# A first stage worked through by chunks of ten tiles, and early loads for a later sum

## The edit

In `front` the statistics are taken by chunks of ten tiles: those of chunk 0 before the loop, those of chunks 1 to 4 between the tiles, two tiles of x a turn. The roots are taken by chunk. Of the 16 counts on VectorE two stay ahead of the loop, of the 34 on ScalarE eight; the others stand between the tiles. The plan is made in turn 30, the scaling of `w_qkv` and the mean squares in turn 35, the stores and loads of the plan's rows in turns 34 and 38. The weight loads for the fold go ahead of x, those of `w_qkv` behind it; the 16 small loads of the attention vectors become one, of a matrix laid out on the host. The loop over the tiles is written out in full (`straight=NT`). In `softmax_numerators` SyncE loads the first four quads of rows for the sums, and the memset of the sums' accumulator is split between VectorE and GpSimd.

```diff
+UPFRONT = 8
+PLAN_AT = NT - COUNTED - UPFRONT + 4
...
+            sp.dma_start(w_rows[:], ...).then_inc(fold_in, 16)
+            sp.dma_start(att[:], io["att"].rearrange("(c p) n -> p c n", p=P)).then_inc(fold_in, 16)
             for n in range(CH):
                 sp.dma_start(x_all[:, n * CT:(n + 1) * CT, :], ...).then_inc(x_in[n], 16)
-            sp.dma_start(w_rows[:], ...).then_inc(weights_in, 16)
...
+                if n == 0:
+                    for k in range(KC):
+                        sp.dma_start(heads(k)[:, :, 1:HD + 1], ...).then_inc(heads_in, 16)
...
-            for h in range(HEADS):
-                for j, a in enumerate((io["a_dst"], io["a_src"])):
-                    sp.dma_start(att[rows, ...], ...).then_inc(att_in, 16)
...
-            pipeline(sp, NT, [(0, store_xn), (1, store_xT), (2, store_h)], R)
+            pipeline(sp, NT, [(0, store_xn), (1, store_xT), (2, store_h), (0, store_steps)], R, straight=NT)
...
-            pool.wait_ge(var_ready, 1)
-            G.tensor_tensor(rstd, half, c.minus_half[:].broadcast_to([P, NT]), ALU.pow)
+            for n in range(CH):
+                pool.wait_ge(var_ready, n + 1)
+                G.tensor_tensor(rstd[:, chunk(n)], half[:, chunk(n)], ..., ALU.pow).then_inc(rstd_ready, 1)
...
+            def between(t, s, i):
+                if t < COUNTED - 2:
+                    count_below(t + 2)
+                for n in range(1, CH):
+                    at = t - 8 * (n - 1) - (n // 4)
+                    if 0 <= at < CT // 2:
+                        stats_of(n * CT + 2 * at, n * CT + 2 * at + 2)
+                    if at == CT // 2:
+                        variance(n)
+                if t == PLAN_AT:
+                    make_plan()
+                if t == PLAN_AT + 5:
+                    mean_squares()
+                    scale_qkv()
...
-            pipeline(dve, NT, [(0, normalise), (3, keep_rows_here)], R)
+            stats_of(0, CT)
+            variance(0)
+            for b in range(2):
+                count_below(b)
+            fold_weights()
+            pipeline(dve, NT, [(0, normalise), (3, keep_rows_here), (0, between)], R, straight=NT)
...
+            for b in range(COUNTED, COUNTED + UPFRONT):
+                count_sign(b)
...
-            pipeline(act, NT, [(1, copy_xT), (2, copy_h)], R)
+            pipeline(act, NT, [(1, copy_xT), (2, copy_h), (0, count_between)], R, straight=NT)
...
 def softmax_numerators(...)
+        @block.sync
+        def _(sp):
+            for q in range(RING):
+                load_rows(nc, sp, q, q, mtab, tile_row, msg, rows_in)
...
 def sum_messages(...)
+            nc.gpsimd.memset(acc[:, half:, 0:HX], 0.0).then_inc(zeroed, 1)
...
-            V.memset(blank[:], 0.0).then_inc(zeroed, 1)
-            V.memset(acc[:, :, 0:HX], 0.0).then_inc(zeroed, 1)
+            V.memset(blank[:], 0.0).then_inc(blank_ready, 1)
+            V.memset(acc[:, 0:half, 0:HX], 0.0).then_inc(zeroed, 1)
```

More of the change, by code:

```diff
@@ L224, in front @@
         mean, rstd, half, var = (pieces.take(NT) for _ in range(4))
-        counts_at = pieces.at
         all_i, all_blocks = pieces.take(ET, I32), pieces.take(ET // 2, BF16)
         below, signs = (pieces.take(ET, BF16).rearrange("p (j n) -> p j n", j=2) for _ in range(2))
-        after_counts = Pieces(spare[:, counts_at:pieces.at])
         middle, part, count = (small.take(NT) for _ in range(3))
@@ L239, in front @@
         xn = sb("xn", [P, R, D])
-        xT, hrow = (after_counts.take(R * n).rearrange("p (s n) -> p s n", s=R) for n in (D, HX))
-        reached = after_counts.take(SG * 2 * B).rearrange("p (g j n) -> p g j n", g=SG, j=2)
-        loaded, weights_in, att_zero, att_in = sem("loaded"), sem("weights_in"), sem("att_zero"), sem("att_in")
+        xT, hrow = (other.take(R * n).rearrange("p (s n) -> p s n", s=R) for n in (D, HX))
+        reached = other.take(SG * 2 * B).rearrange("p (g j n) -> p g j n", g=SG, j=2)
+        loaded, fold_in, heads_in, qkv_in = sem("loaded"), sem("fold_in"), sem("heads_in"), sem("qkv_in")
         x_in = [sem(f"x_in{n}") for n in range(CH)]
@@ L246, in front @@
         folded, wall_ready = sem("folded"), sem("wall_ready")
+        stats_ready = sem("x_stats_ready")
         blocks_cast, counted, signed, summed = sem("blocks_cast"), sem("counted"), sem("signed"), sem("summed")
@@ L254, in front @@
         xn_out, xT_out, h_out = ([sem(f"{n}_out{s}") for s in range(R)] for n in ("xn", "xT", "h"))
+        chunk = lambda n: slice(n * CT, (n + 1) * CT)
         block = ctx.enter_context(nc.Block())
@@ L267, in _ @@
             sp.dma_start(ew, io["edge_w"]).then_inc(loaded, 16)
+            sp.dma_start(w_rows[:], io["W"].rearrange("(c p) k -> p c k", p=P)).then_inc(fold_in, 16)
+            sp.dma_start(att[:], io["att"].rearrange("(c p) n -> p c n", p=P)).then_inc(fold_in, 16)
             x = io["x"]
@@ L271, in _ @@
                              x[n * CT * P:(n + 1) * CT * P, :].rearrange("(t p) d -> p t d", p=P)).then_inc(x_in[n], 16)
[L272 to L276, removed]
+                if n == 0:
+                    for k in range(KC):
+                        sp.dma_start(heads(k)[:, :, 1:HD + 1],
+                                     io["WT"][k * P:(k + 1) * P, :].rearrange("p (h d) -> p h d", h=HEADS)
+                                     ).then_inc(heads_in, 16)
             qkv = io["w_qkv"].rearrange("(c p) n -> p c n", p=P)
-            sp.dma_start(wall[:, :, COL_QK:COL_QK + 2 * D], qkv[:, :, 0:2 * D]).then_inc(weights_in, 16)
-            sp.dma_start(wall[:, :, COL_V:COL_V + D], qkv[:, :, 2 * D:3 * D]).then_inc(weights_in, 16)
+            sp.dma_start(wall[:, :, COL_QK:COL_QK + 2 * D], qkv[:, :, 0:2 * D]).then_inc(qkv_in, 16)
+            sp.dma_start(wall[:, :, COL_V:COL_V + D], qkv[:, :, 2 * D:3 * D]).then_inc(qkv_in, 16)
+            sp.dma_start(norm1[:], io["w_norm1"].rearrange("(c p) -> p c", p=P),
+                         allow_slow_non_contiguous=True).then_inc(qkv_in, 16)
             sp.dma_start(src_i, io["src"].rearrange("(j p) e -> p j e", p=SRC_ROWS)).then_inc(src_in, 16)
-            sp.dma_start(norm1[:], io["w_norm1"].rearrange("(c p) -> p c", p=P),
-                         allow_slow_non_contiguous=True).then_inc(weights_in, 16)
-            sp.wait_ge(att_zero, 1)
-            for h in range(HEADS):
-                rows = slice(HD * h % P, HD * h % P + HD)
-                for j, a in enumerate((io["a_dst"], io["a_src"])):
-                    sp.dma_start(att[rows, HD * h // P, j * HEADS + h:j * HEADS + h + 1],
-                                 a[h, :].rearrange("(d o) -> d o", o=1),
-                                 allow_slow_non_contiguous=True).then_inc(att_in, 16)
             sp.wait_ge(ew_ready, 3)
@@ L294, in _ @@
                     sp.dma_start(wparts[row:row + 4, :], ew_parts[:, j, :]).then_inc(wparts_in, 16)
[L295 to L300, removed]
             def store_xn(t, s, i):
@@ L312, in store_h, with store_steps @@
                 sp.dma_start(htab[bass.ds(t * P, P), :], hrow[:, s, :]).then_inc(h_out[s], 16)
-            pipeline(sp, NT, [(0, store_xn), (1, store_xT), (2, store_h)], R)
-            sp.wait_ge(stored, 32)
-            sp.dma_start(block_row[:], steps[0:1, :]).then_inc(stored, 16)
-            sp.dma_start(tile_row[:], steps[1:2, :]).then_inc(stored, 16)
+            def store_steps(t, s, i):
+                if t == PLAN_AT + 4:
+                    sp.wait_ge(blocks_ready, 1)
+                    sp.dma_start(steps[0:1, :].rearrange("o (g p) -> p (o g)", p=P), block_i[:],
+                                 allow_slow_non_contiguous=True).then_inc(stored, 16)
+                    sp.wait_ge(tiles_ready, 1)
+                    sp.dma_start(steps[1:2, :].rearrange("o (g p) -> p (o g)", p=P), tiles_i[:, :, 0],
+                                 allow_slow_non_contiguous=True).then_inc(stored, 16)
+                if t == PLAN_AT + 8:
+                    sp.wait_ge(stored, 32)
+                    sp.dma_start(block_row[:], steps[0:1, :]).then_inc(stored, 16)
+                    sp.dma_start(tile_row[:], steps[1:2, :]).then_inc(stored, 16)
+            pipeline(sp, NT, [(0, store_xn), (1, store_xT), (2, store_h), (0, store_steps)], R, straight=NT)
             for s in range(R):
@@ L334, in _ @@
             G.tensor_scalar(middle, middle, -0.5, None, ALU.add).then_inc(middle_ready, 1)
-            pool.wait_ge(var_ready, 1)
-            G.tensor_tensor(rstd, half, c.minus_half[:].broadcast_to([P, NT]), ALU.pow).then_inc(rstd_ready, 1)
-            pool.wait_ge(ms_ready, 1)
-            G.tensor_tensor(r1[:], ms[:], c.minus_half[:].broadcast_to([P, NT]), ALU.pow).then_inc(r1_ready, 1)
+            for n in range(CH):
+                pool.wait_ge(var_ready, n + 1)
+                G.tensor_tensor(rstd[:, chunk(n)], half[:, chunk(n)], c.minus_half[:].broadcast_to([P, CT]), ALU.pow
+                                ).then_inc(rstd_ready, 1)
```

(159 more changed lines are left out.)

## The computation

```python
xn = _layernorm(x, axis=-1)                       # (x - mean) / sqrt(var + eps)
h = (xn @ W.T).reshape(n, H, D)                   # first stage
alpha = einsum(h[src], a_src) + einsum(h[dst], a_dst) + sum(enc * h[dst])
ex = jnp.exp(leaky(alpha) - amax[dst])            # softmax_numerators
out = segment_sum(h_src * ex / denom[dst], dst)   # sum_messages
x = x + out + bias + linear_attention(rmsnorm(xn, w_norm1)) + ...
x = x + moe(_layernorm(x))
```

## The kernel as it stood

| | before |
|---|---|
| time, median of 3 runs | 2857.55 us (2856.85 to 2862.32) |
| the profiled execution, own time | 2855.05 us |
| its span in the trace | 2853.2 us |
| granted TensorE clock, mean | 0.918 |
| busy share: PE / DVE / ACT / POOL | 81% / 66% / 41% / 41% |
| `front`: first tile normalised / last projected tile copied to `hrows` | 51.69 us / 145.62 us |
| `sum_messages`: first memset / first matmul on rows | 1301.81 us / 1318.78 us |

### Its profile

One profiled execution on the slowest core, in us unless ns is written; L12 is line 12 of the kernel. 1 busy time (PEld: TensorE's weight loads), 2 busy tenths in 40 slices (PEclk: granted clock), 3 DMA queues, 4 the chain that ended last, 5 costly groups with the idle time before them and its releaser, 6 DMA issues. The chain is left out here.

```text
span 2853.2 us, 49847 instructions
## 1 busy us (share of the span) xinstructions
PE 2311.8 (81%) x10496; PEld 1673.5 (59%) x10497; DVE 1877.9 (66%) x4130; ACT 1165.3 (41%) x2656; POOL 1165.4 (41%) x1086
## 2 busy tenths in 40 slices
PE   2888677877787877626999999542999999999997
PEld 1555455555555655415777777441677777777775
DVE  7445678988787988788999998661343334334443
ACT  5445356666667666623343434220211111111111
POOL 3067477777777777312211110385111111111111
PEclk9989889999899999858999999655999999999999
DMA  6779688998988998406999998593122222222221
GB/s 167 252 239 312 228 257 287 300 292 283 292 286 274 293 292 289 144 0 195 296 293 294 296 294 272 200 313 134 29 34 33 33 34 34 34 34 34 34 34 23
DMA packets 301580, 532.18 MB, mean 187 GB/s; under 512 B 48064, under 2 KB 183037, under 8 KB 288685
## 3 DMA queue, kind: packets, MB, share of 16 engines
q1 hardware_dynamic: 227596, 287.51, 32.6%
q0 software_dynamic: 58736, 135.68, 18.6%
q10 hardware_dynamic: 15152, 108.04, 9.8%
HBM read 346.81 MB, written 184.23 MB: 186 GB/s over the span
## 5 line engine op out<-in xcount | busy, mean ns | idle before, releaser
L544 POOL DMA_INDIRECT msg<-htab,big x784 | 750.6, 957 | 340.3 <-issue 235.4
L1030 PE MATMUL banks<-big,onehotT 128*128 x1760 | 504.2, 411 | 48.9 <-DVE eprod L1160 45.4
L1928 POOL DMA_INDIRECT out<-big,node x105 | 163.5, 1557 | 707.5 <-DVE big L2033 700.3
L1478 PE MATMUL banks<-msg,onehot 128*128 128x264 f32 x1760 | 421.6, 393 | 21.9 <-DVE msg L1433 13.9
L1030 PEld LDWEIGHTS banks<-big,onehotT 128*128 128x128 f32 x1760 | 315.5, 200 | 119.6 <-issue 80.4
L1981 PE MATMUL banks<-w,big 128*128 x1680 | 381.5, 380 | 2.4 <-DVE big L2024 2.4
L1160 DVE TENSOR_TENSOR eprod<-banks,enc 128x528 f32<-128x528 f32 x440 | 306.2, 706 | 114.9 <-PE banks L1030 73.2
L1478 PEld LDWEIGHTS banks<-msg,onehot 128*128 128x128 f32 x1760 | 326.6, 190 | 91.7 <-issue 37.8
L1959 PE MATMUL banks<-big 128*128 x840 | 379.6, 595 | 0.4 <-issue 0.3
L1981 PEld LDWEIGHTS banks<-w,big 128*128 128x128 f32 x1680 | 320.3, 191 | 90.9 <-issue 52.4
L1079 ACT ACTIVATE enc<-banks 128x512 f32<-128x512 f32 x440 | 259.5, 592 | 132.0 <-DVE eprod L1160 111.5
(11 more groups left out here) (326 smaller groups left out, 2897.8 us busy)
## 6 DMA issues: line engine op xcount, KB each, us to landing
msg<-mtab SPq DMA_DIRECT2D x440, 264.0 KB, 3.6
mtab<-msg ACTq DMA_DIRECT2D x98, 1056.0 KB, 5.6
dl_all<-dlrows SPq DMA_DIRECT2D x110, 256.0 KB, 6.1
big<-xs SPq DMA_DIRECT2D x105, 132.5 KB, 2.1
msg<-htab,big POOLq DMA_INDIRECT x784, 4.3
big<-in_w1t SPq DMA_DIRECT2D x8, 1024.0 KB
w<-in_w2t SPq DMA_DIRECT2D x8, 1024.0 KB, 12.4
att_cols<-attr_parts SPq DMA_DIRECT2D x330, 24.0 KB
```

What stands on the lines that cost most here:

```text
L544: nc.gpsimd.indirect_dma_start(msg[:, slot, k, :], None, htab, bass.IndirectOffsetOnAxis(ap=src[:, t:t + 1], axis=0)).then_inc(gathered, 16)
L1030: last = nc.tensor.matmul(hdst_ps[b][:, e, :], onehotT[:, s % 2, 2 * k + e, :], hrows[:, bass.ds(blk[k], 1), :].rearrange("p o n -> p (o n)"),
L1478: last = nc.tensor.matmul(bank(mine[k]), onehot[:, s, 2 * k + e, :], msg[:, s, 2 * k + e, :], start=False, stop=(e == 1), skip_group_check ...
```

## A guess before measuring

It took VectorE's serial prologue, then the stores, to bound the first stage: 32 us earlier, 25 to 27 given back, about 7 from constant addresses, so about 13; with 5.5 in the sums, 18 to 19. Predicted 2838.5 us, range 2824 to 2850.

## Measured

The edit saved 0.75% of the run time.

The change made the kernel faster: 2838.24 us (median of 4 runs, 2832.66 to 2839.95) against 2857.57 us before, 19.3 us less. The ratio is 0.9925, with a 95% interval of 0.9908 to 0.9943. The profiled execution took 2839.95 us, its span is 2837.9 us.

The account below looks back on a forecast made before the run.

Parts of the forecast that it names:

- parts of 13 and 5.5 us: Whole change: the first stage gains about 13 us and the sums about 5.5 us, together about 18 to 19 us.
- The first tile starts near 19 us: First stage: with one x chunk, ten statistics and two counts ahead, the first tile is normalised near 19 us, 32 us earlier.
- SyncE's issue paces the loop, and constant store addresses are worth about 7 us: First stage's loop, written out: two stores in 0.95 us make 1.43 us a tile at SyncE's pace, worth about 7 us.
- 25 to 27 us come back in the loop: First stage's loop: some 42 us of VectorE work move between the tiles, unevenly, giving back 25 to 27 us.
- ScalarE's counts: First stage's loop: ScalarE's counts hold turns 14 to 25 near 1.7 us a tile.
- The strongest way to the other side: Plan's small stores block tile stores, GpSimd's late gathers and root end the stage, its memset crawls: no gain, about 2864 us.
- Half a memset, 5.5 us, in the sums: Start of the sums: VectorE's 11.06 us memset holds the first product; halved, with rows already loaded, it gives about 5.5 us.

## Review

### Why the prediction was right

Main cause: in the first stage the first tile is normalised at 19.55 us in place of 51.69, and 26.7 of these 32.1 us come back as a longer loop, so that the move is worth 5.4 us; writing the loop out is worth another 5.4 (both by the traces). With the first stage's part of the change alone the kernel took 2843.84 us against 2855.47, 11.6 us less; with the sums' part alone (first rows loaded early, memset halved) it took 2849.93 us, 5.5 us less. The forecast of 2838.5 us, made of parts of 13 and 5.5 us, met 2838.24 us. The direction and the two parts were about right (13 stands against 11.6 us); that the number was met to 0.3 us is luck, since terms of 10 us were missing or off and cancelled.

- *The first tile starts near 19 us.* It did, at 19.55: the first chunk of x was awaited until 12.80 us (12 forecast), ten statistics took 3.36 us, and the rest followed as priced. Only the issue of a chunk was misread: 2.8 us is the mean of five issued one behind the other, and the first took 0.47 us (5.27 to 5.74).
- *SyncE's issue paces the loop, and constant store addresses are worth about 7 us.* Right. With the loop written out, which makes the addresses constant and takes out the branches, and nothing else changed, a tile's three stores were issued every 1.48 us, the loop took 81.0 us where it took 86.5, the dense stage began 5.4 us earlier, and the median fell by 7.6 us. VectorE's idle time, which the profile puts down to the stores of xn, was really this: SyncE's own queue waited for others only 0.2 us from 85 to 135 us of the trace of before.
- *25 to 27 us come back in the loop.* The sum was right, its terms were not all. From first to last tile the loop took 107.75 us, 26.7 more than the written-out loop of 81.04. Counted against 1.48 us for each turn of one tile, it lost 8.2 us in turns 0 to 14 with their counts and statistics (from tile 4 on 2.18 us a turn, 2.3 forecast), 8.3 at the plan (its instructions run from 83.70 to 91.68, 8.0 us; 8.5 forecast), 10.0 before tile 4 and 8.5 before tile 39; the written-out loop lost 8.5 against the same pace. The forecast had the first two; the third stood nowhere in it, and the last only as its way to the other side. ScalarE's counts were forecast to hold turns 14 to 25 at 1.7 us; from tile 14 to 30 a tile took 1.47 us, close to SyncE's 1.48. ScalarE too was busy for the whole of 66 to 74.1 us, so these rows do not tell which of the two set that pace.
- *The term that was missing: loads in the queue ahead of the first store.* SyncE still had 13 small and weight DMAs to issue when the first tile was ready, so the first store of a normalised tile (xn) left at 33.16 us, and VectorE, which has four buffers, waited 9.16 us for a free one at tile 4. With those DMAs issued one a turn behind the first stores, the wait fell to 2.13 us, and the dense stage began at 133.29 us in place of 143.42. The forecast ordered VectorE's work and not the queue's.
- *The strongest way to the other side: the plan's small stores block the tile stores, GpSimd's late root ends the stage, its memset crawls.* The first of the three happened. The plan's two stores of 512 single elements each held VectorE up for 8.54 us before tile 39 (6.47 us in the trace of the kernel with the first stage's part alone). Moved behind the loop they freed the tiles and held the stage's end 8.4 us instead, and the kernel took 2842.0 us against 2857.18. So this cost came back in both places tried. The kernel before waited 5.8 us at its tile 4, with the tile stores issued right behind the same two stores (51.22 and 52.13 us), which the forecast had not set apart. The root ended at 120.4 us (112.07 + 8.37), ahead of the last tile's 127.3. GpSimd's half of the memset took 5.60 us beside VectorE's 5.56, which is half of the 11.06 before.
- *Half a memset, 5.5 us, in the sums.* Somewhat low: the first product came 6.9 us earlier after the stage's first DMA (17.1 us before, 10.2 after). Of this 5.5 us are the halved memset (11.06 to 5.56), and 1.4 us come from VectorE starting it earlier (3.04 us after that DMA before, 1.68 after); why it starts earlier was not tested. In both traces the first product follows the end of VectorE's memset by 3.0 us. With this part alone the products then took 476.5 us, as before (475.9), so the gain stayed.

### What to carry to other kernels

Work moved out of a prologue into a loop is worth what the loop's pacing engine leaves free, turn by turn: sum it for the crowded turns and not as an average. List the order of the DMA queue as carefully as that of the engines, since loads that nobody needs soon can stand ahead of the first store, and the profile may call the wait that follows "issue". Where a queue never waits and the engines wait for its stores, it is the limit; writing the loop out, with constant addresses and no branches, was here a cheap way to speed it. And price the small stores of single elements by when they are released, not by their bytes.

### What the runs showed of the hardware

Two stores of 512 four-byte elements each, issued behind the last tile store at 125.92 and 126.41 us, were released only by 134.82, 8.4 us after the second issue, where a whole tile of 128 KB lands in 1.9 us (median of the DMA issues of after). The packets of the DMA engines end long before (same kernel, 126 to 128 us and 128 to 134.8 us):

```profile
DMA packets 1326, 0.25 MB, mean 127 GB/s; under 512 B 1089, under 2 KB 1326, under 8 KB 1326
...
DMA packets 0, 0.00 MB, mean 0 GB/s; under 512 B 0, under 2 KB 0, under 8 KB 0
```

So some 7 of the 8.4 us pass with no packet on record, and what the release waits for is not shown. The Trainium skill, "DMA: Bandwidth & Descriptors", section "Rules for kernel authors", says that a strided or non-contiguous last dimension becomes one descriptor per element; the 1089 packets under 512 B, beside 1024 elements, agree with it. In the middle of the loop the same two stores delay those behind them: a tile's store of xn took 11.7 us to land (median of four; after, 98.8 to 112 us):

```profile
xntab<-xn SPq DMA_DIRECT2D x4, 128.0 KB, 11.7
```

VectorE's memset of 128x6600 took 5.56 us with GpSimd's of the same size running beside it for 3.9 us; it was not slowed, since 128x13200 took 11.06 us before. GpSimd's took 5.60 us; it was not run alone. The Trainium skill, "GPSIMD Engine Reference", section "Specifications", says that the two share their access to SBUF and contend where VectorE works in a two-port mode or with two SBUF inputs. A memset has no input, and the trace shows no slower VectorE here. This does not hold for every instruction of GpSimd: beside VectorE's long memset of the kernel before, which ended at 1315.79 us, GpSimd's first 128x256 tensor-tensor instruction took 6.17 us, where the median of 49 of them is 1.25 us; why was not tested.

```profile
1311.28 6.17 POOL L1411 TENSOR_TENSOR x<-x,rows_in 128x256 f32<-128x256 f32 x1 [89.89 <-DMA x<-in_x]
```
